# Combine's turn reordered with a PSUM bank per parity; second choice's columns on GpSimd, six pair buffers and two queues in the routed mixture

### What does this kernel compute?

```python
eo = eo.reshape(b, E * S, d)                       # 1024 slots
h  = h + jnp.einsum('bkd,blk->bld', eo, c_w)       # the combine, then the next stage's layer norm
...
latent = jax.nn.silu(x_norm @ w_comp)              # projection of the next stage
...
scores = jax.nn.softmax(xf @ w_router.T, axis=-1)
_, top_idx = jax.lax.top_k(scores + expert_bias[None, :], 2)
top_s = jnp.take_along_axis(scores, top_idx, axis=-1)
top_s = top_s / (jnp.sum(top_s, axis=-1, keepdims=True) + 1e-09)
# out = sum over experts of comb * swiglu(x, Wg, Wu, Wd) + swiglu(x, sg, su, sd)
h = h + out.reshape(b, s, d)
```

### What does the change do?

In the combine the two row tiles of a product share a PSUM bank, one bank for even and one for odd turns, so that a product waits for the residual add of two turns earlier. The transposes of an expert's weights come ahead of those of `xr`, and each of the three weight loads is issued as soon as its own staging buffer has been copied, with a semaphore of its own. In the routed mixture the second choice's extra columns are written by one copy on GpSimd, in place of four on VectorE between the blocks of the shared expert. The six blocks of pairs each have a buffer (two old ones, three in `row`, one in `cmp`); even blocks are loaded and stored by SyncE's queue, odd ones by ScalarE's.

```diff
@@ -1126,18 +1126,20 @@
         lat = sb("lat", [128, N])
         stage_gu = sb("stage_gu", [128, 2, FJ, D])
         stage_d = sb("stage_d", [DC, 2, F1])
-        s = phase_sems(ctx, nc, "cmb", "gu_in d_in wt_ps wt_out consts_in wcomp_ready half_ready in0 in1 comb_ps h2_ready var_ready r_ready y_ready y_stored h2_stored xr_ready "
+        s = phase_sems(ctx, nc, "cmb", "gu_in0 gu_in1 d_in wt_ps wt_out consts_in wcomp_ready half_ready in0 in1 comb_ps h2_ready var_ready r_ready y_ready y_stored h2_stored xr_ready "
                  "xrT_ps xrT_ready lat_ps lth_ready lat_ready lat_stored reso_ps th_ready chain passed")
         block = ctx.enter_context(nc.Block())
-        s_in = (s["in0"], s["in1"])
+        s_in, gu_in = (s["in0"], s["in1"]), (s["gu_in0"], s["gu_in1"])
         LOADS = 4 * 16
 
         def run(eng, turn):
 
             turn(0, 0, 0)
-            with eng.Fori(0, B // 2 - 1) as pair:
-                turn(pair * 2 + 1, 1, pair)
+            turn(1, 1, 0)
+            with eng.Fori(0, B // 2 - 2) as pair:
                 turn(pair * 2 + 2, 0, pair + 1)
+                turn(pair * 2 + 3, 1, pair + 1)
+            turn(B - 2, 0, B // 2 - 1)
             turn(B - 1, 1, B // 2 - 1)
 
         @block.sync
@@ -1200,7 +1202,7 @@
                 dve.wait_ge(s_in[u], LOADS * k + LOADS)
                 dve.wait_ge(s["comb_ps"], b + 1)
                 dve.wait_ge(s["h2_stored"], 32 * b)
-                nc.vector.tensor_tensor(h2[:, :, :], psum[:, 0:2, 0:D], h1[:, u, :, :], ALU.add).then_inc(s["h2_ready"], 1)
+                nc.vector.tensor_tensor(h2[:, :, :], psum[:, u, 0:2 * D].rearrange("p (t d) -> p t d", t=2), h1[:, u, :, :], ALU.add).then_inc(s["h2_ready"], 1)
                 dve.wait_ge(s["h2_ready"], b + 1)
                 for j in range(2):
                     st = nc.vector.bn_stats(stats[:, j, :], h2[:, j, :])
@@ -1235,9 +1237,10 @@
 
         @block.scalar
         def _(act):
-            def load_weights(e):
-                for n, of in enumerate((t["ffn_Wg"], t["ffn_Wu"])):
-                    act.dma_start(stage_gu[:, n, :, :], of[e, :, :].rearrange("(j p) d -> p j d", p=128)).then_inc(s["gu_in"], 16)
+            def load_gu(e, n):
+                act.dma_start(stage_gu[:, n, :, :], (t["ffn_Wg"], t["ffn_Wu"])[n][e, :, :].rearrange("(j p) d -> p j d", p=128)).then_inc(gu_in[n], 16)
+
+            def load_d(e):
                 act.dma_start(stage_d[:, :, :], t["ffn_Wd"][e, :, :].rearrange("(c p) f -> p c f", p=DC)).then_inc(s["d_in"], 16)
 
             def copy_gu(e, n):
@@ -1249,23 +1252,30 @@
                 nc.scalar.copy(wdT[:, bass.ds(e, 1), 0:2, :].rearrange("p x j d -> p (x j) d"), psum[:, 6, 0:2 * D].rearrange("p (j d) -> p j d", j=2))
                 nc.scalar.copy(wdT[:, bass.ds(e, 1), 2, :].rearrange("p x d -> p (x d)"), psum[:, 7, 0:D]).then_inc(s["wt_out"], 1)
 
-            load_weights(0)
+            load_d(0)
+            for n in range(2):
+                load_gu(0, n)
 
             def turn(b, u, k):
                 act.wait_ge(s["xrT_ps"], b + 1)
                 act.wait_ge(s["lat_ps"], b)
                 nc.scalar.copy(xrT[:, :, :], psum[0:DC, 2:4, 0:N]).then_inc(s["xrT_ready"], 1)
+                more = not (isinstance(k, int) and k == B // 2 - 1)
                 if u:
                     copy_gu(k, 0)
+                    if more:
+                        load_gu(k + 1, 0)
                 else:
                     copy_d(k)
+                    if more:
+                        load_d(k + 1)
                 act.wait_ge(s["lat_ps"], b + 1)
                 act.wait_ge(s["lat_ready"], b)
                 nc.scalar.activation(lth[:, :], psum[:, 4, 0:N], ACT.Tanh, scale=0.5).then_inc(s["lth_ready"], 1)
                 if u:
                     copy_gu(k, 1)
-                    if not (isinstance(b, int) and b == B - 1):
-                        load_weights(k + 1)
+                    if more:
+                        load_gu(k + 1, 1)
                 act.wait_ge(s["reso_ps"], b + 1)
 
                 nc.scalar.activation(th[:, b, :, :], psum[:, 5, 0:2 * RESO].rearrange("p (t k) -> p t k", t=2),
@@ -1277,10 +1287,11 @@
             def product(b, u, k, tile, groups):
                 if tile == 0 and groups[0] == 0:
                     pe.wait_ge(s_in[u], LOADS * k + LOADS)
-                    pe.wait_ge(s["h2_ready"], b)
+                    if not (isinstance(b, int) and b < 2):
+                        pe.wait_ge(s["h2_ready"], b - 1)
                 at = TILE_AT[tile]
                 for n in range(*groups):
-                    mm = nc.tensor.matmul(psum[:, tile, 0:D], cw[:, u, n, at:at + 128], eo[:, u, n, :],
+                    mm = nc.tensor.matmul(psum[:, u, tile * D:tile * D + D], cw[:, u, n, at:at + 128], eo[:, u, n, :],
                                           start=(n == 0), stop=(n == NG - 1))
                 if tile == 1 and groups[1] == NG:
                     mm.then_inc(s["comb_ps"], 1)
@@ -1313,7 +1324,7 @@
                 mm.then_inc(s["reso_ps"], 1)
 
             def turn_gu(e, n):
-                pe.wait_ge(s["gu_in"], 32 * e + 32)
+                pe.wait_ge(gu_in[n], 16 * e + 16)
                 pe.wait_ge(s["wt_out"], 3 * e + n + 1)
                 for c in range(2):
                     for j in range(FJ):
@@ -1337,11 +1348,11 @@
                 if not following:
                     pe.wait_ge(s["consts_in"], 64)
                 if following:
-                    turned(b - 1)
                     if u:
                         turn_d(k)
                     else:
                         turn_gu(k - 1, 0)
+                    turned(b - 1)
                 product(b, u, k, 1, (0, NG // 2))
                 if following:
                     latent(b - 1)
@@ -2336,13 +2347,18 @@
         s = phase_sems(ctx, nc, "moe", "consts_in half_ready mv_ready rstd_ready y_ready yT_ps yT_out wrT_ps wrT_out "
                  "lg_ps lg_ready lg_exp picked_ready count_ps owner_ready rows_ready meta1_ready ones_ready iota_ready "
                  "g_ps sg_ready h_ready o_ps o_used0 o_used1 sent0 sent1 xs_in0 xs_in1 xs_in2 xsT_ps xsT_ready gate_ps up_ps "
-                 "ssg_ready sh_ready shT_ps shT_ready so_ps so_ready goes_ready so_sent0 so_sent1 pair_in0 pair_in1 sum_ready "
+                 "ssg_ready sh_ready shT_ps shT_ready so_ps so_ready goes_ready so_sent0 so_sent1 pair_in0 pair_in1 pair_in2 pair_in3 pair_in4 pair_in5 sum_ready "
                  "out_stored chain")
         block = ctx.enter_context(nc.Block())
         o_used = (s["o_used0"], s["o_used1"])
         xs_in = (s["xs_in0"], s["xs_in1"], s["xs_in2"])
         so_sent = (s["so_sent0"], s["so_sent1"])
-        pair_in = (s["pair_in0"], s["pair_in1"])
+        pair_in = (s["pair_in0"], s["pair_in1"], s["pair_in2"], s["pair_in3"], s["pair_in4"], s["pair_in5"])
+        BW = PER * 2 * D
+        row_f = row[:, :, :].rearrange("p k w -> p (k w)")
+        pair_bufs = [pair[:, n, :, :, :].rearrange("p k a d -> p (k a d)") for n in range(2)]
+        pair_bufs += [row_f[:, BW * n:BW * n + BW] for n in range(3)] + [cmp[:, :, :, :].rearrange("p k a b -> p (k a b)")]
+        pairs = [x.rearrange("p (k a d) -> p k a d", k=PER, a=2) for x in pair_bufs]
         sent = (s["sent0"], s["sent1"])
         out_v = t["out"].rearrange("b n d -> (b n) d").rearrange("(k p) d -> p k d", p=TM)
         rows_d = sorted_rows(t)
@@ -2368,19 +2384,13 @@
             for i in range(RT):
                 load(i)
 
-            def store(k):
+            for u in range(2):
+                sp.wait_ge(so_sent[u], 16 * (RT // 2))
+            for k in range(0, BLOCKS, 2):
+                sp.dma_start(pairs[k], pairs_v[:, PER * k:PER * k + PER, :, :]).then_inc(pair_in[k], 16)
+            for k in range(0, BLOCKS, 2):
                 sp.wait_ge(s["sum_ready"], k + 1)
                 sp.dma_start(out_v[:, PER * k:PER * k + PER, :], h3[:, PER * k:PER * k + PER, :]).then_inc(s["out_stored"], 16)
-
-            for u in range(2):
-                sp.wait_ge(so_sent[u], 16 * (RT // 2))
-            for k in range(BLOCKS):
-                if k >= 2:
-                    sp.wait_ge(s["sum_ready"], k - 1)
-                sp.dma_start(pair[:, k % 2, :, :, :], pairs_v[:, PER * k:PER * k + PER, :, :]).then_inc(pair_in[k % 2], 16)
-                if k >= 1:
-                    store(k - 1)
-            store(BLOCKS - 1)
             sp.wait_ge(s["out_stored"], 16 * BLOCKS)
 
         @block.gpsimd
@@ -2397,8 +2407,10 @@
                 for k in range(NT):
                     if a == 0:
                         pool.wait_ge(s["rows_ready"], 1)
-                    else:
-                        pool.wait_ge(s["meta1_ready"], k // 6 + 1)
+                    elif k == 0:
+                        pool.wait_ge(sent[0], NT * 16)
+                        nc.gpsimd.tensor_copy(row[:, :, D:D + 2], meta[:, 1, :, :]).then_inc(s["meta1_ready"], 1)
```

(17 more changed lines are left out.)

### What did one profiled run look like?

The page is one execution under the profiler, slowest core; times in us unless marked ns, Lnnn a source line. Parts: engine busy times, 40 slices in busy tenths (PEclk is TensorE's granted clock), DMA queues, the critical chain, the costliest instruction groups (busy, mean ns, idle before and its releaser), DMA issues. The chain is left out here.

```text
span 2180.2 us, 27153 instructions
## 1 busy us (share of the span) xinstructions
PE 1788.6 (82%) x8554; PEld 1351.8 (62%) x8554; DVE 883.5 (41%) x1928; ACT 624.9 (29%) x1061; POOL 359.4 (16%) x533
## 2 busy tenths in 40 slices
PE   2998389996999999996777469999999954999990
PEld 2555143333999999996666346777777752666660
DVE  3455364652223223321222456766666333222222
ACT  1000033434444444440111134444444110122220
POOL 0011011110111111111000022222222004412220
PEclk8777588988999999998888767988889757999995
DMA  4121134433333443434755440000000001111113
GB/s 120 38 75 50 50 53 61 67 50 105 113 116 125 137 136 115 126 123 114 207 174 174 111 112 15 23 23 22 22 22 25 7 6 35 43 33 42 43 35 104
DMA packets 218377, 166.02 MB, mean 76 GB/s; under 512 B 49567, under 2 KB 205579, under 8 KB 218272
## 3 DMA queue, kind: packets, MB, share of 16 engines
q1 hardware_dynamic: 197808, 136.90, 24.1%
q0 software_dynamic: 11424, 20.23, 2.8%
q10 hardware_dynamic: 9072, 7.96, 1.2%
HBM read 115.45 MB, written 50.00 MB: 76 GB/s over the span
## 5 line engine op out<-in xcount | busy, mean ns | idle before, releaser
L1081 PE MATMUL banks<-exp_w,exp_hT 128*128 128x192 f32 x1536 | 254.6, 326 | 0.0
L1081 PEld LDWEIGHTS banks<-exp_w,exp_hT 128*128 128x128 f32 x1536 | 251.2, 190 | 2.4
L1069 PE MATMUL banks<-exp_sls,exp_w1s 128*128 128x512 f32 x960 | 231.8, 399 | 13.6 <-DVE exp_sls L1032 13.6
L1069 PEld LDWEIGHTS banks<-exp_sls,exp_w1s 128*128 128x128 f32 x960 | 182.5, 191 | 50.8 <-issue 14.3
L1018 ACT ACTIVATE exp_hT<-banks,exp_b1T 128x512 f32<-128x512 f32 x192 | 132.2, 689 | 260.6 <-PE banks L1069 260.6
L1028 DVE TENSOR_TENSOR exp_w1s<-exp_w,exp_w1s 128x768 fp32r<-128x768 f32 x32 | 30.7, 958 | 289.2 <-ACT exp_w1s L1008 289.2
L2681 PE MATMUL banks<-ff_wguT,moe_xsT 96*128 x368 | 130.8, 498 | 14.3 <-ACT moe_xsT L2577 14.1
L994 POOL DMA_DIRECT2D eo_dram<-exp_eo x128 | 70.7, 553 | 433.8 <-DVE exp_eo L1042 423.2
L1283 PE MATMUL banks<-cmb_eo,cmb_cw 128*128 128x192 f32 x512 | 105.5, 361 | 21.6 <-DMA cmb_h<-h_dram 18.3
L1283 PEld LDWEIGHTS banks<-cmb_eo,cmb_cw 128*128 128x128 f32 x512 | 95.5, 215 | 23.1 <-DMA cmb_h<-h_dram 18.6
L2681 PEld LDWEIGHTS banks<-ff_wguT,moe_xsT 96*128 96x128 f32 x368 | 66.1, 189 | 61.6 <-issue 25.0
(11 more groups left out here) (373 smaller groups left out, 3007.2 us busy)
## 6 DMA issues: line engine op xcount, KB each, us to landing
exp_w<-in_L_ffn_w_dram SPq DMA_DIRECT2D x32, 576.0 KB, 4.3
exp_w<-in_L_ffn_w_dram SPq DMA_DIRECT2D x32, 384.0 KB, 6.1
exp_w<-in_L_ffn_w_dram SPq DMA_DIRECT2D x64, 192.0 KB, 6.8
eo_dram<-exp_eo POOLq DMA_DIRECT2D x128, 96.0 KB, 5.9
cmb_eo<-eo_dram SPq DMA_DIRECT2D x16, 768.0 KB, 7.5
cmb_cw<-cwT_dram SPq DMA_DIRECT2D x16, 612.0 KB, 4.9
cwT_dram<-dsp_cwT SPq DMA_DIRECT2D x16, 512.0 KB, 4.7
cwT_dram<-dec_blank SPq DMA_DIRECT2D x1, 4508.0 KB, 20.7
```

What stands on the lines that cost most here:

```text
L1069: mm = nc.tensor.matmul(psum[:, j, :], w1s[:, wp, 128 * j:128 * j + 128], sls[:, xp, c, :], start=(n == 0), stop=(n == len(parts) - 1))
L1081: mm = nc.tensor.matmul(psum[:, 6 + n, a * D:a * D + D], hT[:, u, j, at:at + 128], w2[:, u, j, :], start=(j == 0), stop=(j == HJ - 1))
```

### How fast was the old version?

| what | before |
|---|---|
| median of 3 runs | 2167.14 us (2158.45 to 2182.51) |
| the profiled execution's own time | 2181.87 us |
| its span | 2180.2 us |
| TensorE matmul busy | 1788.6 us (82%) |
| VectorE / ScalarE / GpSimd busy | 883.5 / 624.9 / 359.4 us |
| combine, us 1045 to 1220 of the span | TensorE busy 129.6 of 175.0 us, granted clock 0.86, 180 GB/s |
| shared expert, us 1855 to 1911 | TensorE busy 54.6 of 56.0 us, granted clock 0.96, 40 GB/s |
| end, us 2128 to 2180 | TensorE 0.4, VectorE 11.5 of 52.0 us, 108 GB/s |

### What did the forecast say?

The prediction took three stretches, the combine, the routed mixture's start and the end, to lie on the path to the end. Savings of 25, 17 and 14 us sum to 56, less 4 for the clock: 2167 - 52 = 2115 us, range 2094 to 2140.

### Did it help?

The kernel now needs 3.1% less time.

The changed kernel took 2101.03 us (median, 2091.82 to 2106.41) against 2166.93 us of the kernel before (2158.45 to 2182.51): 65.9 us less, a ratio of 0.9687 with a 95% interval of 0.9644 to 0.9729. Its profiled execution took 2098.18 us with a span of 2096.4 us.

What follows compares the result with a forecast made beforehand.

Steps and rivals of the forecast that it cites:

- The wait of 24.5 us for the down weights goes: In the combine: the load starts two turns ahead, so TensorE's 24.5 us of waiting for it should go.
- The transposes put ahead and the second bank take 9 us of the waits: In the combine: these two edits take about a third of the remaining waits for xr and the residual add, some 9 us.
- 8 us come back as waits for transfers in the shorter turn: In the combine: the turn shortens from about 12.1 to 10 us, its transfers stay, so some 8 us of waits return.
- 4 us are lost to a lower clock in the denser combine: In the combine: 4 us left off the 56 us sum for a lower granted clock.
- The second scatter bounds the routed mixture, and the first sorted tile starts 17 us earlier: In the routed mixture: TensorE starts on the sorted tiles near 1894 and not at 1911.38, 17 us saved.
- Two queues and six buffers take 14 us off the end: At the end: 48 us for 5.6 MB become some 34 us on two queues without buffer waits, 14 us saved.
- the two queues share one rate: At the end: part of the strongest no-gain case, 2152 us at worst or 2170 with a lower clock; no separate chance.
- its 25: In the combine: 25 us saved, after some 8 us of returning transfer waits and before 4 us for the clock.

### Why was the prediction right about the size and wrong in the terms?

The forecast was 2115 us with a range of 2094 to 2140, and 2101.03 us was measured, 65.9 us less than before where 52 were forecast. The direction was right, and so was the combine as the largest gain; four terms of the sum were not, and the start of the sorted tiles had a price that the sum left out.

**The main cause of the outcome** is that the combine's loads of the next expert's weights start as soon as their buffers are free. With the loads put back alone the changed kernel took 2153.4 us, 4 us less than the kernel before (2157.4); with the early loads alone the kernel before took 2131.4 us, 26 us less. In the profiles the combine was 203.8 us long before, 158.7 after, 171.9 with the early loads alone and 211.0 with all but them. So the early loads alone bring some 32 of the combine's 45 us, 24.5 us of waiting and 7.6 us of TensorE's busy time; the new order of the transposes and the second bank bring some 10 us, and only on top of them.

- *The wait of 24.5 us for the down weights goes.* Right: no such wait is left.
- *The transposes put ahead and the second bank take 9 us of the waits for `xr` (the normalised rows that TensorE transposes) and for the residual add.* They took 5.4 us (27.8 to 22.4). With the loads put back, the new order was worth nothing: a wait of 1.3 us and one of 4.3 us became one of 5.8 us.
- *8 us come back as waits for transfers in the shorter turn.* None came. The rate rose from 174 to 234 GB/s and the share of the DMA engines from 0.60 to 0.79, with no wait for a next load; that the queue was active through much of the turn was no sign that it was full.
- *4 us are lost to a lower clock in the denser combine.* This is the step that failed in its sign: 14 us were won in the profiled execution, and 8.5 to 10.5 us in three others with the same combine. The granted clock rose from 0.83 to 0.98, since TensorE fell to its lower level behind each wait of some 4 us, and the eight product records behind it took 2.5 to 2.8 us and not 1.5. With that wait filled by useless products and nothing else changed, they took 1.49 us and the combine's own work 13.0 us less. The Trainium skill, "TensorE: Matmul & The Clock Gate", section "HAM oscillation — how this bites in real kernels", tells the same of a loop whose waits for transfers return in each turn: the array starts cold (at its lower clock) each time, and that is paid in every turn. The traces agree, with 0.83 before and 0.98 after.
- *The second scatter bounds the routed mixture, and the first sorted tile starts 17 us earlier.* Right, 17.7 us. The sum put nothing for what follows: TensorE now stands idle 5.2 us ahead of the first tile, runs the first two tiles at the lower level, and the 46 tiles take 6.0 us more. With that idle time filled they took 216.6 us again and not 222.7.
- *Two queues and six buffers take 14 us off the end.* They took 6.0 us. This term was mis-sized because two queues were taken to carry more than one: 34 us for the 5.6 MB would be 165 GB/s, and both kernels moved 144 to 146 GB/s at a busy share of 0.40. That the two queues share one rate had been named as a rival, and it came true. With each transfer of 102 partitions cut into 96 and 6, still on two queues, the end moved 260 GB/s and took 30.2 us and not 46.1. The 6.0 us are pauses that went, in which the kernel before moved 63 to 85 GB/s; six buffers on one queue were not tried. The Trainium skill, "DMA: Bandwidth & Descriptors", has both parts of it: section "Issuing engines are not separate DMA queues" says that the queues of different engines end on the same 16 DMA engines, and section "Why a DMA increments its semaphore by 16 and not by 1" that a transfer issued by these queues is spread over the largest number of engines up to 16 that divides the outer size of both its sides. An estimate by that rule is 6 engines for 102 partitions, 0.375 of the 16; the measured share is 0.40, and 1.09 with the cut.

So the total was near by luck, because errors of either sign met: the combine gave 20 us more than its 25 (24 more than the 21 left after the 4 for the clock), the tiles took back 6 and the end gave 8 less.

### What carries over to other kernels?

A wait that returns every few turns costs more than its own length where TensorE's clock falls behind it: price the work behind it at the higher level when you forecast its removal, and price the new idle time in front of a stage when a change creates one. Refill a buffer as soon as it has been read, in the order in which it is needed next, before reordering the compute around the load; moving the consumer ahead only moves the wait. Where a transfer's rate stays far below what the same chip moves elsewhere, look at its share of the engines and at its partition count before adding queues.

### What did the runs show of the hardware?

- The six waits of 4.0 to 4.3 us for the down weights, and single ones of 5.2 to 5.8 us, were each followed by records at up to twice the time (2.5 to 2.8 us where 1.5 us is full speed, 5.48 us where it is 2.84 us). The slow stretch could last longer than the wait: behind the idle time of 5.2 us the granted clock was 0.50 from 1828 to 1840, though TensorE was busy 11.2 of these 12.0 us. Behind the wait of 20.2 us in the shared expert of the kernel before it was 1.00 again from 1860, 4 us after the wait had ended.
- Behind waits of 0.8 to 1.9 us the eight records mostly took 1.57 us, and sometimes not: four profiled executions of the changed combine have one, four, three and three turns with slow records there, up to 2.93 us. What sets these turns apart no run shows; they are most of the 5.8 us by which the four differ.
- Transfers over 102 partitions moved 144 GB/s on one queue and 146 on two, outside the pauses (139 to 151 in slices of 4 us); cut into 96 and 6 they moved 260 GB/s.
- An indirect scatter of 102 rows cost GpSimd 1.39 us from issue to issue, 1.08 to 1.09 of it busy, whether VectorE worked beside it or not; 48 of them bound the routed mixture's start in the kernel after.
- Code that is the same in all kernels varied: the stretch of attention took 520.1 to 539.2 us in eight profiled executions. A difference of 6 us is better read from its own stretch than from the total.
